# Pair products from SBUF, and three PSUM banks in turn for VectorE's layer-2 blocks

### What does this kernel compute?

```python
e = stack([tbl_f[ids[:, f]] for f in range(39)], axis=1)      # 512 x 39 x 16
x0 = xk = e
for W in (f0, f1, f2):                                        # 128 outputs each
    z = einsum('bfd,bgd->bfgd', x0, xk).reshape(b, f * g, d)
    xk = einsum('bpd,pm->bmd', z, W)
    outs.append(xk)
z = sum(concatenate(outs, axis=1), axis=-1)
h = maximum(concatenate([z, dense_ctx], 1) @ W_top1 + b_top1, 0)
h = maximum(h @ W_top2 + b_top2, 0)
y = h @ W_top3
```

### What does the change do?

`base_ps` and ScalarE's copy into it go away; the pair products read `base` in SBUF. The freed bank joins `l2_ps`: VectorE's blocks take banks 0, 1 and 2 in turn, ScalarE's take 3 and 4. A block for VectorE now waits for the products of the block three before it, not two. As `base` is overwritten only when the pairs of the group before are done, its load moves behind the seven shifted loads.

```diff
+DBANKS = 3
+def d_bank(G, s, tt):
+
+    return (2 * (SLOTS * G + s) + tt) % DBANKS
...
-        l2_ps = ctx.enter_context(nc.psum_tensor("l2_ps", [P, 4, 512], F32))
-        base_ps = ctx.enter_context(nc.psum_tensor("base_ps", [P, 512], F32))
+        l2_ps = ctx.enter_context(nc.psum_tensor("l2_ps", [P, DBANKS + 2, 512], F32))
...
-                sp.wait_ge(base_kept, G)
-                load_base(gi)
                 for t in range(KT):
                     sp.wait_ge(l1_done, KT * (G - 1) + t + 1)
                     load_shifted(gi, t)
+                load_base(gi)
...
-            def keep_base(G):
-                act.wait_ge(base_in, 16 * (G + 1))
-                if G > 0:
-                    act.wait_ge(pairs_ok, KT * G)
-                nc.scalar.copy(base_ps[0:R, :], base[:]).then_inc(base_kept, 1)
...
-                                                l2_ps[:, 2 + tt, i * M:(i + 1) * M], ACT.Copy,
+                                                l2_ps[:, DBANKS + tt, i * M:(i + 1) * M], ACT.Copy,
...
-                nc.vector.tensor_tensor(shifted[:, t, :], base_ps[0:R, :], shifted[:, t, :], ALU.mult).then_inc(pairs_ok, 1)
+                nc.vector.tensor_tensor(shifted[:, t, :], base[:], shifted[:, t, :], ALU.mult).then_inc(pairs_ok, 1)
...
-                y = l2_ps[:, tt, i * M:(i + 1) * M]
+                y = l2_ps[:, d_bank(G, s, tt), i * M:(i + 1) * M]
...
                             if t == 0:
-                                dve.wait_ge(base_kept, G + 2)
+                                dve.wait_ge(base_in, 16 * (G + 2))
                             form_pairs(G + 1, t)
...
-                if not (first and gi == 0 and u < 4):
-                    if j % 2 == 0:
-                        before = u // 4 - 1 if u >= 4 else SLOTS - 1
-                        pe.wait_ge(fma_done, FMAS * (G if u >= 4 else G - 1) + fma_count(before, FPB - 1, tt))
-                    else:
-                        pe.wait_ge(act_scaled, SCALED * G + 10 * p + j - 2 + tt)
+                if j % 2 == 0:
+                    before = 2 * (SLOTS * G + u // 4) + tt - DBANKS
+                    if before >= 0:
+                        pe.wait_ge(fma_done, FMAS * (before // (2 * SLOTS))
+                                   + fma_count(before // 2 % SLOTS, FPB - 1, before % 2))
+                elif not (first and gi == 0 and u < 4):
+                    pe.wait_ge(act_scaled, SCALED * G + 10 * p + j - 2 + tt)
...
-                y = l2_ps[:, u % 4, 0:NF[j] * M]
+                bank = DBANKS + tt if j % 2 else d_bank(G, u // 4, tt)
+                y = l2_ps[:, bank, 0:NF[j] * M]
```

More of the change, by code:

```diff
@@ L152, in build @@
         e_stored, base_in, tq_in = sem("e_stored"), sem("base_in"), sem("tq_in")
-        base_kept, ebd_ok = sem("base_kept"), sem("ebd_ok")
+        ebd_ok = sem("ebd_ok")
         shifted_in = [sem(f"shifted_in{t}") for t in range(KT)]
@@ L371, in keep_z @@
                 nc.scalar.copy(z3t[:], z_ps[:, 0:P]).then_inc(z3_kept, 1)
-            keep_base(0)
             keep_x1_hi(0, 0, True)
@@ L382, in chunk @@
                     for s in range(SLOTS):
[L383 to L386, removed]
                         if ahead and s == 8:
@@ L399, in _ @@
             for q in range(QS - TILES, QS):
-                keep_g(CHUNKS - 1, q, (g_ps, base_ps, l2_ps[:, 0], l2_ps[:, 1])[q % TILES])
+                keep_g(CHUNKS - 1, q, (g_ps, l2_ps[:, 2], l2_ps[:, 0], l2_ps[:, 1])[q % TILES])
             keep_z(CHUNKS - 1)
@@ L480, in _ @@
                                     ALU.subtract).then_inc(w1l_ok, 1)
-            dve.wait_ge(base_kept, 1)
+            dve.wait_ge(base_in, 16)
             for t in range(KT):
@@ L670, in _ @@
             for q in range(QS - TILES, QS):
+                if q == QS - 3:
+                    pe.wait_ge(fma_done, FMAS * NG - 2 * FPB)
                 if q == QS - 2:
                     pe.wait_ge(fma_done, FMAS * NG)
-                layer3_g(end, q, (g_ps, base_ps, l2_ps[:, 0], l2_ps[:, 1])[q % TILES], q % TILES == 0)
+                layer3_g(end, q, (g_ps, l2_ps[:, 2], l2_ps[:, 0], l2_ps[:, 1])[q % TILES], q % TILES == 0)
             for f in range(F):
```

### Where does the old version spend its time?

One profiled execution on the slowest core, in us unless ns is written; L12 is line 12 of the kernel. 1 busy time (PEld: TensorE's weight loads), 2 busy tenths in 40 slices (PEclk: granted clock), 3 DMA queues, 4 the chain that ended last, 5 costly groups with the idle time before them and its releaser, 6 DMA issues.

```text
span 726.2 us, 10405 instructions
## 1 busy us (share of the span) xinstructions
PE 655.0 (90%) x2792; PEld 489.2 (67%) x2792; DVE 486.4 (67%) x1513; ACT 395.5 (54%) x1319; POOL 534.1 (74%) x547
## 2 busy tenths in 40 slices
PE   0589959898998999999998999999998999999997
PEld 0267637576675777777775767777776777777777
DVE  3478648666685767766785866767676676767560
ACT  2056617475564647474564746555574655656560
POOL 6789938969696887877787786877789675565650
PEclk9999979999999999999999999999998999999999
DMA  6543821221212121211222122131212212000000
GB/s 198 130 123 88 268 74 47 69 59 28 86 30 86 41 76 49 68 58 20 82 41 76 47 69 58 22 95 28 75 47 69 58 17 95 19 1 6 0 1 1
DMA packets 76942, 45.46 MB, mean 63 GB/s; under 512 B 57665, under 2 KB 60609, under 8 KB 76627
## 3 DMA queue, kind: packets, MB, share of 16 engines
q1 hardware_dynamic: 71762, 43.51, 21.1%
q0 software_dynamic: 5120, 1.29, 2.5%
HBM read 41.49 MB, written 1.97 MB: 60 GB/s over the span
## 4 chain that ended last, share of the span: by engine, by line
PE 50%; POOL 16%; DMA 12%; SPq 10%; DVE 6%; issue 5%; ACT 1%; DVEq 0%; POOLq 0%
PE l_ps L564 11%; PE l_ps L566 10%; PE l_ps L565 10%; PE l_ps L549 8%; POOL e_g L272 6%; POOL scaled L293 5%; DVE xd L449 5%; DMA e_dram<-e_g 4%; DMA e_g<-in_table,idx_all 4%; SPq L201 4%; PE g_ps L577 3%; SPq L204 3%; DMA tq<-e_dram 3%; PE z_ps L585 3%; POOL scaled L295 3%
## 5 line engine op out<-in xcount | busy, mean ns | idle before, releaser
L355 ACT ACTIVATE scaled<-l_ps,ebd 128x128 f32<-128x128 f32 x1216 | 332.4, 385 | 265.6 <-PE l_ps L566 245.3
L449 DVE SCALAR_TENSOR_TENSOR xd<-l_ps,ebd,xd 128x128 f32<-128x128 f32 x1216 | 348.9, 344 | 142.2 <-PE l_ps L566 137.7
L564 PE MATMUL l_ps<-w1h,x1h 128*128 128x512 f32 (+1 forms) x640 | 322.6, 504 | 39.5 <-DVE xd L449 37.2
L293 POOL TENSOR_TENSOR scaled<-scaled 128x512 f32<-128x512 f32 x192 | 243.1, 1288 | 133.7 <-ACT scaled L355 133.3
L565 PE MATMUL l_ps<-w1l,x1h 128*128 128x512 f32 (+1 forms) x640 | 250.7, 392 | 0.0
L566 PE MATMUL l_ps<-w1h,x1l 128*128 128x512 f32 (+1 forms) x640 | 250.7, 392 | 0.0
L564 PEld LDWEIGHTS l_ps<-w1h,x1h 128*128 128x128 f32 x640 | 122.3, 191 | 98.3 <-DVE xd L449 44.4
L272 POOL DMA_INDIRECT e_g<-in_table,idx_all x160 | 155.9, 975 | 32.3 <-issue 15.4
L565 PEld LDWEIGHTS l_ps<-w1l,x1h 128*128 128x128 f32 x640 | 123.0, 192 | 42.1 <-issue 25.4
L549 PE MATMUL l_ps<-shifted,w 120*128 120x512 f32 x224 | 121.2, 629 | 27.1 <-DVE shifted L418 27.1
L566 PEld LDWEIGHTS l_ps<-w1h,x1l 128*128 128x128 f32 x640 | 121.8, 190 | 25.2
(11 more groups left out here) (55 smaller groups left out, 179.8 us busy)
## 6 DMA issues: line engine op xcount, KB each, us to landing
shifted<-e_dram SPq DMA_DIRECT2D x112, 240.0 KB
base<-e_dram SPq DMA_DIRECT2D x16, 240.0 KB
e_g<-in_table,idx_all POOLq DMA_INDIRECT x160, 2.5
gs<-in_f SPq DMA_DIRECT2D x1, 2496.0 KB, 11.5
w<-in_f SPq DMA_DIRECT2D x1, 2496.0 KB, 12.5
eblk<-ebd SPq DMA_DIRECT2D x128, 10.0 KB
e_dram<-e_g SPq DMA_DIRECT2D x16, 80.0 KB
tq<-e_dram SPq DMA_DIRECT2D x64, 16.0 KB
```

Source lines behind the costliest of these rows:

```text
L293: nc.gpsimd.tensor_tensor(s[step + 1], s[step], s[step + 1], ALU.add).then_inc(pool_added, 1)
L355: last = nc.scalar.activation(scaled[:, 2 * ja + tt, i * M:(i + 1) * M], l2_ps[:, 2 + tt, i * M:(i + 1) * M], ACT.Copy, scale=ebd[:, gi, t ...
L449: nc.vector.scalar_tensor_tensor(out=acc, in0=y, scalar=e_col, in1=acc, op0=ALU.mult, op1=ALU.add).then_inc(fma_done, 1)
L564: nc.tensor.matmul(y, xh, w1h[:, rows], start=True, stop=False)
```

### What were the times without the change?

| what | value |
|---|---|
| profiled execution, time / span | 727.98 / 726.2 us |
| median of 3 runs | 727.59 us |
| TensorE matmul busy | 655.0 us (90%) |
| VectorE busy | 486.4 us (67%) |
| ScalarE busy | 395.5 us (54%) |
| GpSimd busy | 534.1 us (74%) |
| TensorE's matmuls L565 and L566, 640 each | mean 392 ns, overlapping |
| ScalarE's copy of base to PSUM, L338, 16 | median 766 ns |
| GpSimd's add of 128x512, L293, 192 | mean 1288 ns |
| GpSimd's add of 128x256, L298, 63 | mean 742 ns |
| GpSimd's gather issue, L272, 160 | mean 975 ns |
| chain that ended last | PE 50%, POOL 16%, DMA 12%, SyncE's queue 10%, DVE 6% |

### What did the forecast say?

TensorE sets the pace (90% busy), with a loop through GpSimd, the store, tq's loads, VectorE and layer-2 blocks touching that bound. 727.6 - 12 (bank) + 14 (hold-ups) + 1 (late pairs) gave about 730 us, range 717 to 741.

### Did it help?

The kernel now needs 2.1% more time.

The kernel after takes 741.95 us (median of 4 runs, 740.29 to 744.73) beside 727.45 us before: a ratio of 1.0206, 95% interval 1.0158 to 1.0255. That is 14.5 us between the two medians, or 15 us by the ratio. The profiled execution took 743.44 us with a span of 741.6 us. The forecast was 730 us, 717 to 741.

The account below looks back on a forecast made before the run.

Parts of the forecast that it names:

- the third bank: VectorE's layer-2 blocks: TensorE runs one block further, then stops at the pairs' contraction; at most 0.85 us a group, 12 us won.
- late pairs: TensorE's contraction of the pairs: pair products that come late and that TensorE meets, some 1 us lost.
- hold-ups: Pair products beside GpSimd's work: mean delay 0.3 us on VectorE, 0.5 us on GpSimd's next instruction; 14 us lost.
- the load of `base`: SyncE's queue: base lands right behind the seventh shifted load, some 5 us before first use; no wait expected.
- ScalarE's copies: The 16 copies that go away lie on ScalarE, idle 46% of the span; counted as nothing.

### Why was the prediction wrong?

The forecast was 730 us, made of 12 us won by the third bank, 14 us lost as VectorE's pair products and GpSimd's work hold each other up, 1 us of late pairs, and nothing for the later load of `base`. It was 741.95 us. The direction held, but no term of that sum had its size: the bank gave nothing, the hold-ups with their late pairs cost about 7.5 us and not 15, and the load of `base` cost 8. The first two misses partly cancel each other in the sum.

**The main cause.** The kernel is 15 us slower for two reasons of about the same size, and the third bank makes up for neither. The first is that the pair products now have two inputs in SBUF, and that such an instruction and GpSimd's adds hold each other up. With that operand alone moved from PSUM to SBUF in the kernel before, the time rose by 7.3 us to 733.26; with the whole change but `base` loaded as early as before, it was 733.61 us, 7.7 us more than the kernel before. The second is the late load of `base`: the same kernel with the late load is the kernel after, some 8 us slower again. That the third bank makes up for neither is the doing of the hold-ups. With an instruction as long (676 ns) and one tensor input in place of the product, three banks gave 710.07 us and two 725.35, so the bank is worth 15.3 us; with products from SBUF three banks took 733.61 us, 23.5 us more than that, and two banks 733.26.

**What was said of hold-ups: a mean delay of 0.3 us on VectorE, mostly hidden.** The mean was less, 0.18 us (863 against 681 ns), but it wasn't all hidden. The median product took 692 ns, and six waited for two of GpSimd's adds in a row, 1.65 to 2.29 us; in the kernel with `base` loaded early one took 3.61 us. The forecast allowed for one instruction in the way and took the average. Five of the six begin 2.4 us behind the turn of tq, where VectorE has just waited for it and GpSimd works back to back, on the very loop that sets the pace; TensorE stopped 1.51 us behind one of them. A row of the kernel before already had the mechanism: VectorE's add of 256 columns took 0.83 us, not 0.43, and ended 0.28 us behind the add of GpSimd that it had met. On GpSimd 0.5 us was forecast for each product. In the means of the gathers and of the adds of 256 and 128 columns it was some 23 us over 112 products, 0.2 us each. The forecast also put adds and gathers into one term. A gather already in progress didn't lengthen a product (29 of 0.68 to 0.69 us); the adds did.

The Trainium skill, "SBUF — State Buffer", section "Who interferes with whom", says that VectorE and GpSimd share a pair of ports as an exclusive lock, and that a VectorE instruction with two SBUF inputs contends with a GpSimd instruction that reads SBUF. The trace agrees in part. The pair product that began 0.24 us into GpSimd's adds ended 0.56 us behind the second. But where a product began 0.32 us before two adds, it took 0.98 us and they 1.94 in place of 1.48, so both were lengthened; and a product that began 0.55 us before two adds ended only after both. The same section of the Trainium skill says that `tensor_reduce` never contends on trn2; the trace agrees: the 112 sums here took 671 to 686 ns beside the same adds.

**What was said of the third bank: 12 us, as TensorE then stops at the contraction of the pairs.** This is the step that failed most, by 12 us: the bank's gain was added to the hold-ups as if the two were independent. The term had about the right size only without hold-ups, where the bank gave 15.3 us (725.35 to 710.07 us). With products from SBUF it gave nothing: 733.26 us with two banks and 733.61 with three, and with base late 740.02 and 741.95 us (1.0202 and 1.0206 of the kernel before). TensorE, one block further ahead, comes to the contraction earlier and waits there for the delayed product: from 200 to 560 us, with products from SBUF and `base` in time, its waits for a bank fell from 14.4 us with two banks to 8.8 with three, and its waits for a pair rose from 2.6 to 7.7 us. Its mean granted clock over the whole execution fell as well, from 0.981 to 0.970, which by an estimate costs up to 8 us. The forecast had named the stop at the contraction, but priced the late pairs at 1 us and the clock at nothing.

**What was said of the load of base: behind the seven shifted loads, in time.** That holds in the steady groups, where base is issued behind the contraction of the seventh pair and wanted after the next group's first slot: no wait shows there. It fails once, at the start, where group 1's loads are wanted as soon as they are issued: one wait of 9.7 us. With base loaded early again the time fell from a ratio of 1.0206 to 1.0095, about 8 us, and 6.8 us with two banks. This is the second step that failed, a term that was put at nothing: the order of the queue was judged by a steady group, and the first wasn't looked at. Part of it is TensorE's clock: the matmuls of 512 columns that took 0.39 us took 0.63 us after the stop. The kernel after over short stretches of time (columns: length, busy time of TensorE and its count, weight loads, VectorE, ScalarE, GpSimd, granted clock, DMA share, GB/s):

```profile
50.00:55.50 5.50, 0.00 (x0) 0.00 (x0) 0.65 (x2) 0.00 (x0) 2.34 (x3) 0.61 0.57 157
55.50:58.00 2.50, 2.32 (x4) 1.22 (x5) 2.50 (x12) 0.00 (x0) 0.00 (x0) 0.50 0.47 59
58.00:60.00 2.00, 2.00 (x6) 1.61 (x5) 0.49 (x1) 0.95 (x4) 0.00 (x0) 0.50 0.04 6
60.00:62.00 2.00, 2.00 (x7) 1.54 (x6) 0.35 (x1) 1.33 (x5) 1.73 (x2) 0.63 0.10 14
62.00:64.00 2.00, 2.00 (x10) 1.48 (x9) 1.69 (x7) 0.30 (x2) 1.78 (x2) 1.00 0.12 18
```

The granted clock fell during the stop and stayed at the lower of its two levels, 1.2 GHz, until about 61.5 us; the kernel before has 1.00 in all these stretches.

**What was said of ScalarE's copies: nothing to win.** Right: with sums in place of the products, 725.28 us with the copies and 725.35 without.

What stays open: a kernel with three banks and the real product read from PSUM would need nine banks where both kernels use eight, and none was run, so the 15.3 us are shown only with an instruction of the same length in its place. How the 7.3 us split between VectorE's stretched products and GpSimd's later gathers and adds wasn't separated, and the share of the clock in the bank's lost gain is an estimate.

### What carries over to other kernels?

Where GpSimd is busy most of the time, a copy of one operand to PSUM can be what keeps VectorE and GpSimd apart: here an operand read 7 times a group from PSUM spared 7.3 us, and with another bank for TensorE an instruction of one tensor input in the product's place spared 23.5. Before such a bank is taken for something else, look in the trace for the places where VectorE's instructions with two SBUF inputs meet GpSimd's adds, and at the longest of them, not the mean. And when a load is moved to the end of its queue, check the first group apart from the steady ones: here only the first had no slack, and it cost 7 to 8 us.

### What was not expected of the hardware?

A VectorE instruction with two SBUF inputs need not get its turn after GpSimd's current instruction. In the kernel after six products stood through two adds in a row (1.65 to 2.29 us for one that takes 0.68), and with `base` loaded early one took 3.61 us, through two adds that began 0.55 us after it did.

Gathers and products meet in one order only. In the kernel after, a gather's issue that began while a pair product was in work took 1.23 us or more in 37 of 39 cases. Where the product began during the gather, the gather took 0.91 to 0.98 us in 33 of 34 cases, and the products that met gathers and no add took 0.68 to 0.69. The gather's mean was 1054 ns against 975 before; with one-input sums in the products' place it was 987.
